# Factor sum on TensorE, bias added by GpSimd, early head weights, first norms inside the head loop, and a new order of the middle

### Which function is being tuned?

```python
x = layernorm(x + mamba2(x, ...))                    # 64 heads of 64; setup and head loop
# similarity softmax (L0_xattn)
kv = ctx @ W_k.T + b_k                               # (4, 256, 64)
out = einsum('bij,bjd->bid', x, kv)
sim = einsum('bid,bjd->bij', out, kv) * 256 ** -0.5
sim = (sim - mean(sim)) * rsqrt(var(sim) + 1e-6) * ln_gamma + ln_beta
x = layernorm(x + softmax(sim))
# feed-forward (L0_ffn), 8 factors of 256 x 256
mixed = einsum('btd,rde->bte', x, factors)           # summed over r
x = layernorm(x + mixed / sqrt(8) + bias)
# next block starts: h = gelu(x @ w_in + b_in)
```

### Which lines change?

- Setup: the factor sum is made by eight matmuls with the identity, accumulated in one bank of PSUM that `ps_dt` leaves free, and copied out by ScalarE behind its first tanh. The second turn of TensorE waits for that copy. The bias is loaded to all partitions and no longer scaled. The weights of the first two head steps are loaded here.
- Head loop: at step 36 VectorE takes the statistics of the four tiles of the first two batches and GpSimd their roots; at step 63 VectorE scales the four tiles.
- Middle: the norm of batches 0 and 1 is gone from it, the bias is added to x by GpSimd once x is transposed, the feed-forward starts without the bias matmul, and all four engines' orders are changed.

```diff
@@ -185,6 +185,7 @@
         IN, SIM, MIX, OUT = range(4)
+        first = (2, 0, 0, 0)
         in_loaded = sem("in_loaded")
@@ -210,7 +211,8 @@
                 def turn_x(n, b):
-                    pe.wait_ge(normed[n], 2 * (b + 1))
+                    if n or b >= 2:
+                        pe.wait_ge(normed[n], 2 * (b + 1 - first[n]))
                     if b:
@@ -242,11 +244,10 @@
                     for h in range(HALVES):
-                        pe.matmul(ps_ff[:, h, :], chip.ones[0:1, :], chip.ff_bias[:, 0:D], start=True, stop=False)
                         for k in range(KD):
...
                             m = pe.matmul(ps_ff[:, h, :], x_feat[:, k, t * P:(t + 1) * P], chip.ff_w[:, k, :],
-                                          start=False, stop=(k == KD - 1))
+                                          start=(k == 0), stop=(k == KD - 1))
                     m.then_inc(ff_made, 1)
@@ -266,8 +267,8 @@
                 mix(1)
+                similarity(1)
                 turn_x(0, 2)
-                similarity(1)
                 mix(2)
@@ -314,10 +315,12 @@
-                for b in range(BATCH):
+                for b in range(3):
                     write_feat(0, b)
...
                 exps(0)
+                write_feat(0, 3)
+                keep_mix(3)
                 exps(1)
@@ -338,10 +341,10 @@
                     two = of_batch(b)
-                    pool.wait_ge(stats_ready[n], 2 * (b + 1))
+                    pool.wait_ge(stats_ready[n], 2 * (b + 1 - first[n]))
                     pool.tensor_scalar(var_eps[:, n, two], mean_var[:, n, two, 1], 1e-6 if n == SIM else LN_EPS, None,
                                        ALU.add).then_inc(eps_added[n], 1)
-                    pool.wait_ge(eps_added[n], b + 1)
+                    pool.wait_ge(eps_added[n], b + 1 - first[n])
                     pool.tensor_tensor(rstd[:, n, two], var_eps[:, n, two], chip.minus_half[:, 0:2],
@@ -350,9 +353,29 @@
                     pool.tensor_scalar(twice[:, k, k * P:(k + 1) * P], chip.ident[:, :], 2.0, None, ALU.mult)
-                for n, b in ((IN, 0), (IN, 1), (IN, 2), (IN, 3), (SIM, 0), (SIM, 1), (SIM, 2), (MIX, 0), (SIM, 3), (MIX, 1),
-                             (MIX, 2), (OUT, 0), (MIX, 3), (OUT, 1), (OUT, 2), (OUT, 3)):
-                    root(n, b)
+                def add_bias(b):
+                    pool.wait_ge(turned[1], b + 1)
+                    both = x[:, of_batch(b), :]
+                    pool.tensor_tensor(both, both, chip.ff_bias[:, :].unsqueeze(1).to_broadcast([P, 2, D]), ALU.add).then_inc(biased, 1)
+
+                root(IN, 2)
+                root(IN, 3)
+                root(SIM, 0)
+                root(SIM, 1)
+                root(MIX, 0)
+                root(SIM, 2)
+                root(MIX, 1)
+                add_bias(0)
+                root(SIM, 3)
+                root(MIX, 2)
+                add_bias(1)
+                root(OUT, 0)
+                root(MIX, 3)
+                add_bias(2)
+                root(OUT, 1)
+                add_bias(3)
+                root(OUT, 2)
+                root(OUT, 3)
@@ -372,7 +395,7 @@
                 def scale(n, which, b):
-                    dve.wait_ge(rstd_ready[n], b + 1)
+                    dve.wait_ge(rstd_ready[n], b + 1 - first[n])
                     for t in (2 * b, 2 * b + 1):
@@ -409,32 +432,29 @@
                     dve.wait_ge(ff_made, b + 1)
+                    dve.wait_ge(biased, b + 1)
                     dve.scalar_tensor_tensor(out=both, in0=ps_ff[:, :, :], scalar=RANK ** -0.5, in1=both,
...
-                stats_x(IN, 0)
-                stats_x(IN, 1)
-                scale(IN, 0, 0)
                 stats_x(IN, 2)
-                scale(IN, 0, 1)
                 stats_x(IN, 3)
...
                 sim_stats(0)
+                sim_norm(0)
                 sim_stats(1)
-                sim_norm(0)
+                add_share(0)
+                sim_norm(1)
                 sim_stats(2)
-                sim_norm(1)
-                add_share(0)
-                sim_stats(3)
-                sim_norm(2)
                 scale(MIX, 1, 0)
                 add_share(1)
-                sim_norm(3)
+                sim_norm(2)
+                sim_stats(3)
                 scale(MIX, 1, 1)
                 add_share(2)
+                sim_norm(3)
                 add_ffn(0)
@@ -663,7 +683,7 @@
     chip.ff_w = early[:, 3 * TOK:3 * TOK + KD * D].rearrange("p (k d) -> p k d", k=KD)
-    chip.ff_bias = early[0:1, 3 * TOK + KD * D:]
+    chip.ff_bias = early[:, 3 * TOK + KD * D:3 * TOK + KD * D + D]
     kept = Part(chip, "m2", outer)
@@ -677,6 +697,8 @@
     chip.m2_x_parts = [kept.sb(n, [P, KD, TOK], F32R) for n in ("x_high", "x_low")]
+    chip.m2_w = kept.sb("w", [P, 2, M2_W])
+    chip.m2_w_loaded = [chip.sem("m2_w_loaded0"), chip.sem("m2_w_loaded1")]
     with ExitStack() as held:
@@ -730,9 +752,11 @@
                 sp.dma_start(chip.m2_wo[:, :, :], dram["m2_wo"]).then_inc(wo_loaded, 16)
-                sp.dma_start(chip.ff_bias[:, 0:D], dram["L0_ffn_bias"]).then_inc(bias_loaded, 16)
+                sp.dma_start(chip.ff_bias[:, :], dram["L0_ffn_bias"].partition_broadcast(P)).then_inc(tables_loaded, 16)
                 sp.dma_start(chip.xa_gamma[:, :], dram["L0_xattn_ln_gamma"].partition_broadcast(P)).then_inc(tables_loaded, 16)
                 sp.dma_start(chip.xa_beta[:, :], dram["L0_xattn_ln_beta"].partition_broadcast(P)).then_inc(tables_loaded, 16)
+                for q in range(2):
+                    sp.dma_start(chip.m2_w[:, q, :], dram["m2_w"][q]).then_inc(chip.m2_w_loaded[q], 16)
                 sp.dma_start(chip.x_tok[:, :, :], dram["x_tok"]).then_inc(chip.x_tok_loaded, 16)
@@ -766,9 +790,6 @@
                 pool.tensor_copy(chip.m2_ident[:, :], chip.ident[:, :]).then_inc(tables, 1)
-                pool.wait_ge(bias_loaded, 16)
-                pool.tensor_scalar(chip.ff_bias[:, 0:D], chip.ff_bias[:, 0:D], RANK ** 0.5, None, ALU.mult).then_inc(bias_ready, 1)
-                pool.wait_ge(bias_ready, 1)
                 pool.wait_ge(vec_ready, 2)
@@ -806,8 +827,14 @@
                 turn(0, soft)
+                pe.wait_ge(factors_loaded, 16)
+                for n in range(RANK):
+                    m = pe.matmul(ps_dt[:, 1, 1, :], chip.ident[:, :], factors[:, n, :, :].rearrange("p k d -> p (k d)"),
+                                  start=(n == 0), stop=(n == RANK - 1))
+                m.then_inc(factors_summed, 1)
                 pe.wait_ge(cum_ready, BATCH)
                 pe.wait_ge(kv_tok_kept, 1)
+                pe.wait_ge(factors_kept, 1)
                 turn(1, cum)
@@ -859,6 +886,10 @@
                                    ACT.Tanh).then_inc(tanh_ready, 1)
+                    if which == 0:
+                        act.wait_ge(factors_summed, 1)
+                        act.activation(chip.ff_w[:, :, :], ps_dt[:, 1, 1, :].rearrange("p (k d) -> p k d", k=KD),
+                                       ACT.Copy).then_inc(factors_kept, 1)
                     scale_out(range(12 + 10 * which, 22 + 10 * which))
@@ -878,11 +909,6 @@
-                dve.wait_ge(factors_loaded, 16)
-                flat = lambda lo, hi: factors[:, lo:hi, :, :].rearrange("p r k d -> p (r k d)")
-                then_wait(dve.tensor_tensor(flat(0, 4), flat(0, 4), flat(4, 8), ALU.add))
-                then_wait(dve.tensor_tensor(flat(0, 2), flat(0, 2), flat(2, 4), ALU.add))
-                dve.tensor_tensor(chip.ff_w[:, :, :].rearrange("p k d -> p (k d)"), flat(0, 1), flat(1, 2), ALU.add)
                 dve.wait_ge(ln_ready, 1)
@@ -945,7 +971,7 @@
         sb, ps, sem = part.sb, part.ps, part.sem
-        w = sb("w", [P, 2, M2_W])
+        w = chip.m2_w
         w_parts = [sb(n, [P, 2, M2_W], F32R) for n in ("w_high", "w_low")]
@@ -958,6 +984,8 @@
         zeros = sb("zeros", [P, 512], BF16)
+        ln_raw, ln_mean_var = sb("ln_raw", [P, 4, 6]), sb("ln_mean_var", [P, 4, 2])
+        ln_var_eps, ln_rstd = sb("ln_var_eps", [P, 4]), sb("ln_rstd", [P, 4])
         rms = sb("rms", [P, 4])
@@ -1012,14 +1042,14 @@
-        CLOSE, SUM, ADD = M2_CT + 1, M2_CT + 2, M2_CT + 3
+        CLOSE, SUM, ADD, NORM = M2_CT + 1, M2_CT + 2, M2_CT + 3, M2_CT + 4
...
                 def step(g, q, u, half, _):
-                    if half is None:
+                    if half is None or is_step(g, 0, 1):
                         return
@@ -1066,6 +1096,12 @@
                                            ALU.pow).then_inc(rms_inv_ready, 1)
+                    if is_step(g, NORM):
+                        pool.wait_ge(ln_stats_ready, 4)
+                        pool.tensor_scalar(ln_var_eps[:, :], ln_mean_var[:, :, 1], LN_EPS, None, ALU.add).then_inc(ln_eps_added, 1)
+                        pool.wait_ge(ln_eps_added, 1)
+                        pool.tensor_tensor(ln_rstd[:, :], ln_var_eps[:, :], chip.minus_half[:, 0:1].to_broadcast([P, 4]),
```

(26 more changed lines are left out.)

### What did one profiled run look like?

How to read it: one execution, slowest core, us unless ns; L and a number is a source line. 1 busy time by engine, 2 the same in 40 slices (tenths; PEclk the granted TensorE clock), 3 DMA queues, 4 the chain that set the end, 5 groups by cost and what they waited for, 6 DMA issues and landing times. The chain is left out here.

```text
span 1548.6 us, 23383 instructions
## 1 busy us (share of the span) xinstructions
PE 1401.7 (91%) x7344; PEld 921.2 (59%) x7344; DVE 1097.3 (71%) x1678; ACT 948.7 (61%) x1982; POOL 785.1 (51%) x628
## 2 busy tenths in 40 slices
PE   4899999999999967867999987699998999999974
PEld 2577878877777745324555562355556855556553
DVE  6566666776666656587999937799996666655635
ACT  6677777767777722367989716599892344544431
POOL 6477888877777842104989900299894100000011
PEclk8799999999999986998999999799999999999985
DMA  6111111111111020001000000300001200000001
GB/s 244 47 34 34 34 34 34 34 35 34 34 34 34 20 68 0 1 0 61 1 1 1 1 0 0 125 1 1 1 1 35 76 1 1 1 1 1 1 1 34
DMA packets 19485, 42.61 MB, mean 28 GB/s; under 512 B 4589, under 2 KB 7734, under 8 KB 18646
## 3 DMA queue, kind: packets, MB, share of 16 engines
q1 hardware_dynamic: 19414, 41.70, 8.1%
HBM read 40.45 MB, written 1.05 MB: 27 GB/s over the span
## 5 line engine op out<-in xcount | busy, mean ns | idle before, releaser
L1060 POOL TENSOR_TENSOR m2h_G<-m2h_G,m_cb 128x768 f32<-128x768 f32 x128 | 233.5, 1824 | 78.9 <-ACT m2h_G L1096 78.8
L1252 DVE SCALAR_TENSOR_TENSOR m2h_conv<-m2h_ps_x,m_vec,m2h_conv 128x506 f32<-128x506 f32 (+2 forms) x192 | 143.0, 745 | 115.8 <-ACT m2h_conv L1106 107.5
L1096 ACT ACTIVATE m2h_G<-m2h_ps_diff,m_minus_cum_tok 128x256 f32<-128x256 f32 (+1 forms) x512 | 173.3, 422 | 29.7 <-PE m2h_ps_diff L1172 29.1
L1659 POOL TENSOR_TENSOR bmr_state<-bmr_state,bmr_c_row 128x512 f32<-128x512 f32 x128 | 159.7, 1278 | 25.0 <-DVE bmr_state L1720 25.0
L1659 POOL TENSOR_TENSOR fmr_state<-fmr_state,fmr_c_row 128x512 f32<-128x512 f32 x128 | 159.3, 1273 | 25.6 <-DVE fmr_state L1720 25.6
L117 POOL TENSOR_SCALAR ran_ln_var_eps<-ran_ln_mean_var 128x2 f32<-128x2 f32 x4 | 1.0, 253 | 284.9 <-DVE ran_ln_mean_var L110 284.9
L1779 PE MATMUL fmr_ps_y<-fmr_state,ident 128*128 128x512 f32 x256 | 126.7, 595 | 0.2
L1779 PE MATMUL bmr_ps_y<-bmr_state,ident 128*128 128x512 f32 x256 | 126.5, 594 | 0.2
L1139 PE MATMUL m2h_ps_out<-m_wo,m2h_hidden 128*128 (+1 forms) x512 | 120.7, 379 | 0.0
L1720 DVE TENSOR_TENSOR_SCAN fmr_state<-fmr_decay,fmr_ps_inp 128x512 f32<-128x512 f32 x96 | 110.3, 1200 | 11.7 <-PE fmr_ps_inp L1767 7.9
L1720 DVE TENSOR_TENSOR_SCAN bmr_state<-bmr_decay,bmr_ps_inp 128x512 f32<-128x512 f32 x96 | 110.2, 1200 | 11.6 <-PE bmr_ps_inp L1767 8.2
(11 more groups left out here) (380 smaller groups left out, 3541.6 us busy)
## 6 DMA issues: line engine op xcount, KB each, us to landing
m2h_w<-in_m_w SPq DMA_DIRECT2D x64, 256.0 KB, 2.6
raw_w<-in_ra_w SPq DMA_DIRECT2D x8, 768.0 KB, 5.7
m_wo<-in_m_wo SPq DMA_DIRECT2D x1, 4096.0 KB, 17.0
m2s_factors<-in_L_ffn_factors SPq DMA_DIRECT2D x1, 2048.0 KB, 8.0
raw_w_r<-in_ra_w_r SPq DMA_DIRECT2D x8, 176.0 KB, 3.6
x_feat<-in_x_feat SPq DMA_DIRECT2D x1, 1024.0 KB, 4.7
x_tok<-in_x_tok SPq DMA_DIRECT2D x1, 1024.0 KB, 20.4
bm_w_xz<-in_fm_w_xz SPq DMA_DIRECT2D x1, 1024.0 KB, 5.4
```

The source lines that it names most:

```text
L1060: pool.tensor_tensor(G[:, q, b, :, :], G[:, q, b, :, :], chip.m2_cb[:, 2 * half + b, :].unsqueeze(1).to_broadcast([P, 2, M2_BLOCKS]), ALU. ...
L1096: e = act.activation(G[:, q, b, h, lo:hi], ps_diff[:, n % 2, lo:hi], ACT.Exp, bias=chip.m2_minus_cum_tok[:, 4 * half + 2 * b + j, h, bass. ...
L1252: m = dve.scalar_tensor_tensor(out=out, in0=ps_x[:, :].rearrange("p (b t) -> p b t", b=2)[:, :, 0:SEQ - back], scalar=chip.m2_vec[:, bass. ...
L1659: pool.tensor_tensor(state[:, j, :], state[:, j, :], c_row[:, S % 2, :], ALU.mult).then_inc(read_ready, 1)
```

### What were the times without the change?

| what | us |
|---|---|
| time, median of 3 runs (lowest, highest) | 1557.61 (1552.01, 1557.69) |
| the profiled execution's own time, its span | 1550.73, 1548.6 |
| span: busy share of PE, DVE, ACT, POOL | 91%, 71%, 61%, 51% |
| setup, 0 to 47 us: busy PE, DVE, ACT, POOL; granted clock | 23.21, 31.67, 31.45, 25.16; 0.78 |
| start of the head loop, 47 to 57 us | 7.37, 1.47, 4.19, 4.53; 0.53 |
| head loop, 296 to 312 us | 16.00, 11.18, 11.96, 13.00; 1.00 |
| middle, 559.5 to 595 us | 22.48, 26.09, 7.54, 11.31; 0.60 |
| middle, 595 to 628 us | 27.46, 12.53, 9.23, 5.84; 0.81 |
| one BATCH_NORM_STATS2 of x_tok, one BATCH_NORM_AGGREGATE (medians) | 0.409, 0.174 |

### Did it help?

The edit saved 0.67% of the run time.

The kernel after takes 1544.2 us, the median of 6 runs (1543.7 to 1546.5), against 1557.65 us before (6 runs, 1551.3 to 1560.4). The ratio is 0.9933, 95% interval 0.9909 to 0.9957: 10.4 us faster. The two profiled executions are 6.9 us apart (1550.73 and 1543.81 us; spans 1548.6 and 1541.9 us).

The account below looks back on a forecast made before the run. TensorE was taken to set the head loop's pace, and in the middle VectorE first and TensorE later. The terms summed as 0.5 + 2 - 1.5 + 8.5 = 9.5 us, from 1557.6 to 1548 us, range 1540 to 1555.

Parts of the forecast that it names:

- Setup, 0.5 us forecast: Setup: its end hangs on ScalarE, which wins a 1.32 us wait and pays 0.6 us for the new copy; gain about 0.5 us.
- Start of the head loop, 2 us forecast: Loop start: ScalarE's 3.12 us wait for the first weights goes, TensorE's opening work keeps part; gain about 2 us.
- Halfway, 1.5 us loss forecast: Halfway in the head loop: statistics add 2.3 us to a VectorE step with a 1.51 us gap; loss about 1.5 us.
- Last step, free by forecast: Last step of the head loop: VectorE's four scalings fit into a gap of 1.68 us.
- Middle, 3.6 us by earlier transposes: Start of the middle: two batches come ready, so the first transposes no longer wait for their norms, 3.6 us.
- Middle, first exponentials 5.5 us sooner: Middle: batch 0's exponentials start about 5.5 us sooner; about 5 us reach the second add of the feed-forward.
- Middle, 3.5 us by the bias matmuls: Middle after the second feed-forward add: TensorE is the limit and loses its bias matmuls, 3.5 us more.
- case for slower: Setup, loop, middle: half-clock factor matmuls, norms costing 3.7 us, bias additions holding VectorE; 1565 us, chance of slower 0.05.

### Why was the prediction right, and where it was not?

The forecast was 1548 us, 9.5 us faster; measured were 10.4 us by the ratio. The direction holds and most terms do, but the size holds in part by luck. The old kernel's executions fall into a faster and a slower group: the waits were read in one of the faster group, against which the change gained 6.7 us, and the starting median of 1557.6 us lay in the slower group. Two misses cancelled in part: a sum too large for the faster group, and a gain from leaving the slower one that the sum did not have.

**Main cause.** The middle lost 8.25 us in the profiled executions (69.88 to 61.63 us), for two reasons: the norms of the first two batches were no longer ahead of its first transposes, and TensorE no longer did eight bias matmuls. With the norms put back into the middle the kernel took 3.2 us more in the mean, with the bias matmuls put back 1.9 us more. The early fetch of the first weights is the next cause: without it the kernel took 2.7 us more. The new order (-0.2 us) and the factor sum (-0.6 us) cost nothing measurable when undone; with the old order, though, the executions had mean clocks of 0.952 to 0.958 against 0.952 to 0.953, so its figure is not that of the waits alone. These five sum to 7.0 us (3.2 + 1.9 + 2.7 - 0.2 - 0.6), each good to 1.3 to 2.1 us.

**What the forecast did not have: nearly half of the old kernel's executions ran at a lower clock.** Of 87 executions of the kernel before, 49 took 1550 to 1555 us and 38 took 1555.7 to 1563 us; where the clock is known it is 0.948 to 0.952 in the first group (but for one at 0.945) and 0.941 to 0.945 in the second. Against the first group, whose mean is 1551.5 us, the kernel after (1544.8 us, none of 6 over 1547) gains 6.7 us, which is what the profile and the parts give. Against all of them, mean 1555.3 us, it gains 10.5 us. The other 3.8 us come from the slower group not occurring any more. With the norms alone or the bias alone moved out of the middle, no execution of 10 was in it; with the new order alone, 5 of 10 were. Profiles of one execution from each group differ by 5.1 us in the middle, where the same four matmuls of a context product took 1.08 us in one and 1.97 us in the other. The start at 1557.6 us was taken as one number, though its three runs already spanned 5.7 us: that is the step that failed, and it hid that the sum was about 3 us too large.

**Setup, 0.5 us forecast.** Right in kind: the end did hang on ScalarE's scaling of the output weights, and the setup ended 0.2 us earlier in the pair of profiles. One pair is too few for such a size: the setup ended at 46.85 to 47.7 us in five profiles on the kernel before and at 45.7 to 46.8 us in five with the identity matmuls. These took 8.64 us, not 7, at a granted clock of 0.81, and made ScalarE wait 0.23 us. With the factor sum put back on VectorE the setup ended 0.7 us later, but the first half of the loop was 0.64 us shorter, so together they gained nothing.

**Start of the head loop, 2 us forecast.** Mechanism right, somewhat undersized: the first step's product came 2.85 us earlier relative to the setup's end, and with the fetch put back in the loop the kernel took 2.7 us more.

**Halfway, 1.5 us loss forecast.** The size came true (1.54 us over two steps) by another cause. The forecast blamed the statistics on VectorE and the power on GpSimd. With both taken out of the new kernel's loop the two steps took the same 16.8 us, and put alone into the old kernel's loop they made them 0.13 us longer (15.41 against 15.28 us), so they cost next to nothing: GpSimd's multiplication was held 3.7 us and TensorE did not need it sooner. The granted clock of that stretch was 0.88 instead of 1.00; why it dipped is open. Another 0.75 us went in the first half of the loop, unforeseen; with the factor sum back on VectorE only 0.11 us of it was left, so it came with the identity matmuls, by a cause that is open too.

**Last step, free by forecast.** Nearly: the four scalings took 2.33 us beside GpSimd, where the gap was 1.68 us, and the middle began 0.4 us later than the loop's pace gave. With the norms back in the middle these 0.4 us were gone.

**Middle, 3.6 us by earlier transposes.** Right: with the norms alone moved, the second feed-forward add came 3.2 us sooner, and in the new kernel it came 4.1 us later with the norms put back.

**Middle, first exponentials 5.5 us sooner.** The two profiles show 3.2 us (18.1 to 14.9 us into the middle), but they are not at like clock: in the old kernel's it rose after 13 us, in the new one's not before 27 us. In the old kernel's profile from the slower group, where it was low up to the same product, the exponentials came at 20.3 us, 5.4 us later than in the new kernel. So the term was right at equal clock. At that clock the earlier norms are worth 3.9 us and the new order 1.3 us. What reached the second add was 2.7 us in the pair of profiles, where 5 us were forecast, and 7.8 us against the profile of the slower group.

**Middle, 3.5 us by the bias matmuls.** Too small for the pair of profiles, too large for the part. Behind the second add the middle took 28.7 us before and 23.2 us after. With the bias matmuls in the old kernel this stretch was 28.4 to 29.3 us in four profiles, at granted clocks of 0.76 to 0.82; with the bias alone moved to GpSimd it was 22.9 us, at 0.92. But with the matmuls put back in the new kernel it was 24.0 us, at a clock of 0.97, and the whole cost 1.9 us. A pair of them took 1.22 us at the low clock and 0.69 us at the high one, and the feed-forward matmuls beside them changed likewise, so the worth of this part hangs on the clock at which the stretch runs. VectorE also paid for GpSimd's additions, 1.07 us for each of two pairs, which the forecast had only in its case for slower.

**After the middle, nothing forecast.** 1.7 us were given back in the next stage, whose first matmul group took 66.3 instead of 64.6 us. In profiles of all these kernels it took 64.6, 66.3, 68.0 or 68.9 us, the longer ones with a lower clock, and the unchanged old kernel alone had both 64.6 and 68.0 us. So no part of the change is needed to explain it.

### What carries over to other kernels?

Look at the spread of the executions and at each one's granted clock before taking the median as the start: where a kernel's stage leaves TensorE gaps, a change may gain or lose as much by the clock that it is granted as by the work it removes. Before two profiles are compared in such a stage, compare the durations of one and the same matmul in both; where they differ, the distance between two positions is not the worth of the change. Here it made two parts that add look as if they did not. A part whose forecast cost shows up at its place and in its size is not thereby its cause; take it out and look again.

### What did the runs show of the hardware?

- Two executions of one program on one core were 9 us apart (1550.7 and 1559.9 us) with mean granted clocks of 0.948 and 0.944. They differed by 5.1 us in the middle and by 3.4 us in the matmul group behind it, and by 0.1 us in the head loop.
- VectorE's operation with two inputs in SBUF took 1.94 us a pair beside a GpSimd addition of 1.26 us and 0.87 us without. The Trainium skill, "SBUF — State Buffer", section "Who interferes with whom", says that such an operation and a GpSimd operation that reads SBUF share a port pair, and that one of them is fully blocked meanwhile; the trace agrees, as the 1.07 us more are most of the addition's 1.26 us. The adds at step 35 of the kernel before fit this too: four took 4.26 us beside GpSimd's work, and four at the loop's end, with one input in PSUM and GpSimd idle, took 1.66 us.
- The clock dipped in an otherwise full head loop, at step 36, behind a gap of 1.85 us on TensorE (0.88 between 338 and 352 us in the kernel after), in seven of eleven profiles. The kernel before has the same gap there, and its clock stayed at 1.00.
